# One more exp tile and one step more lag between the score and value matmuls of attention

**Profiler page.** How to read it: one execution, slowest core, us unless ns; L and a number is a source line. 1 busy time by engine, 2 the same in 40 slices (tenths; PEclk the granted TensorE clock), 3 DMA queues, 4 the chain that set the end, 5 groups by cost and what they waited for, 6 DMA issues and landing times.

```text
span 837.4 us, 9709 instructions; the slowest of 8 cores (824.9 to 837.4 us)
## 1 busy us (share of the span) xinstructions
PE 612.2 (73%) x3056; PEld 286.5 (34%) x3056; DVE 412.4 (49%) x694; ACT 405.6 (48%) x585; POOL 40.8 (5%) x67
## 2 busy tenths in 40 slices
PE   0256576648888889888889888764680649999991
PEld 0245454413333333333333333321230534444440
DVE  1555556334444444444444441384887671544543
ACT  0577777527777777877777778021122320000000
POOL 2700000010000000000000000110000000000000
PEclk9975656559989999998998998887885778999996
DMA  8832331079600000000000000697453101234231
GB/s 169 214 133 102 115 138 51 0 115 166 123 1 1 2 0 1 1 1 1 1 1 0 1 1 1 150 171 257 159 193 151 51 1 26 101 144 158 101 140 61
DMA packets 15585, 67.02 MB, mean 80 GB/s; under 512 B 5800, under 2 KB 5808, under 8 KB 9392
## 3 DMA queue, kind: packets, MB, share of 16 engines
q0 software_dynamic: 10624, 32.85, 17.5%
q1 hardware_dynamic: 4912, 33.56, 11.5%
HBM read 65.70 MB, written 16.78 MB: 98 GB/s over the span
## 4 chain that ended last, share of the span: by engine, by line
PE 48%; DVE 23%; DMA 10%; ACT 9%; issue 8%; DVEq 1%; POOL 0%; ACTq 0%; POOLq 0%; SPq 0%
PE psF L1028 14%; PE psO L627 6%; PE psS L641 6%; PE psO L630 6%; PE psS L644 5%; DMA xmid<-xre 2%; DVE woL L614 2%; DVE recB L611 2%; DMA Wt<-wt 2%; DMA wqkva_b<-wqkva 2%; DMA ktwt_b<-ktwt 2%; ACT den_r L673 2%; PE psC L389 2%; DVE st6b L753 2%; DVE st6c L805 2%
## 5 line engine op out<-in xcount | busy, mean ns | idle before, releaser
L649 ACT ACTIVATE eS<-psS 128x1024 bf16<-128x1024 f32 x256 | 247.7, 1021 | 75.1 <-PE psS L644 72.9
L1028 PE MATMUL psF<-Wt,lnT 128*128 128x512 bf16 x512 | 114.2, 385 | 0.7 <-DVE xaT L947 0.7
L627 PE MATMUL psO<-eS,V 128*65 128x512 bf16 x256 | 100.7, 393 | 18.4 <-DVE woL L614 18.4
L641 PE MATMUL psS<-QX,cT 128*128 128x512 bf16 x256 | 102.1, 399 | 6.7 <-ACT eS L649 4.8
L644 PE MATMUL psS<-QX,cT 128*128 128x512 bf16 x256 | 102.4, 400 | 0.0
L630 PE MATMUL psO<-eS,V 128*65 128x512 bf16 x256 | 100.6, 393 | 0.0
L784 PE MATMUL psW<-wo_b,woL 128*128 128x512 bf16 x256 | 67.9, 433 | 32.9 <-DVE xre L797 29.4
L758 ACT ACTIVATE rstdb<-mvb,eps_b 128x1 f32<-128x1 f32 x16 | 4.7, 294 | 152.8 <-DVE mvb L756 152.8
L363 PE MATMUL psP<-ident_b,lnb 128*128 128x128 bf16 x256 | 30.7, 287 | 63.7 <-ACT slab L371 31.8
L1028 PEld LDWEIGHTS psF<-Wt,lnT 128*128 128x128 bf16 x512 | 49.9, 99 | 64.1 <-issue 6.9
L559 DVE CAST QT<-psPr 64x512 bf16<-64x512 f32 x32 | 21.8, 683 | 73.5 <-PE psPr L552 73.5
(11 more groups left out here) (124 smaller groups left out, 744.0 us busy)
## 6 DMA issues: line engine op xcount, KB each, us to landing
xtmp<-x_full SPq DMA_DIRECT2D x16, 1024.0 KB, 5.0
Wt<-wt POOLq DMA_DIRECT2D x16, 512.0 KB, 20.0
xre<-x_full SPq DMA_DIRECT2D x8, 1024.0 KB, 5.6
xmid<-xre POOLq DMA_DIRECT2D x8, 1024.0 KB, 4.6
xre<-xmid SPq DMA_DIRECT2D x8, 1024.0 KB, 4.8
out<-xre POOLq DMA_DIRECT2D x8, 1024.0 KB, 4.2
wo_b<-wo POOLq DMA_DIRECT2D x1, 4096.0 KB, 30.4
wqkva_b<-wqkva POOLq DMA_DIRECT2D x1, 768.0 KB, 18.2
```

Of the source, the lines that this page charges most:

```text
L627: e.matmul(psO[0:65, 0:512], Vsb[kt][:, h * 65:(h + 1) * 65], eS[kb][:, 0:512], start=(kt == 0), stop=(kt == RT_F - 1), skip_group_check=True)
L641: e.matmul(psS[ks][:, 0:512], cT[:, kt * 128:(kt + 1) * 128], QX[hb][:, 0:512], start=True, stop=True)
L649: lambda e, kb=kb, ks=ks: e.activation(eS[kb][:, :], psS[ks][:, 0:1024], AF.Exp, scale=SCALE))
L1028: inst = e.matmul(psF[qb][:, c * 512:(c + 1) * 512], lnT2[q][:, t * 128:(t + 1) * 128], Wt_sb[t][:, c * 512:(c + 1) * 512], start=(t == 0) ...
```

**Timings so far.**

- time, median of 2 runs: 838.52 us (838.21 to 838.84)
- the profiled execution's own time: 838.91 us
- its span, slowest core: 837.4 us (cores 824.9 to 837.4)
- TensorE matmul busy: 612.2 us, 73%
- VectorE busy: 412.4 us, 49%
- ScalarE busy: 405.6 us, 48%
- exps, L649: 256, mean 1021 ns, 247.7 us
- score matmuls, L641 and L644: 512, 204.5 us busy
- value matmuls, L627 and L630: 512, 201.3 us busy
- value matmuls in the chain that ended last: L627 6%, L630 6% of the span

**Computes.**

```python
x = x + layernorm(attention(layernorm(x)))      # x: 4 x 2048 x 2048, float32
x = x + layernorm(ffn(layernorm(x)))            # W (2048 x 2048) + top-2 of 8 LoRA experts
# attention (16 heads, 64 + 64 wide queries and keys, 64 wide values):
attn = jnp.einsum('bhqd,bhkd->bhqk', query_states, key_states) * SOFTMAX_SCALE
attn = jax.nn.softmax(attn.astype(jnp.float32), axis=-1)
out = jnp.einsum('bhqk,bhkd->bhqd', attn, value_states)
out = out.transpose(0, 2, 1, 3).reshape(b, s, NH * V_DIM) @ wo
```

**Change tried.**

`eS` gets a sixth buffer, and the value matmuls stand five tiles behind the scores in place of four. The last five tiles' value matmuls stand at the end of a head. Nothing is added to or taken from the work.

```diff
-            eS = [E2(nc.sbuf_tensor(f"eS{i}", [128, NQ], BF16)) for i in range(5)]
+            eS = [E2(nc.sbuf_tensor(f"eS{i}", [128, NQ], BF16)) for i in range(6)]
...
                 def emit_av(kt):
-                    kb = kt % 5
+                    kb = kt % 6
...
                 for kt in range(RT_F):
-                    kb = kt % 5
+                    kb = kt % 6
...
-                    if kt >= 4:
-                        emit_av(kt - 4)
+                    if kt >= 5:
+                        emit_av(kt - 5)
...
+                emit_av(RT_F - 5)
                 emit_av(RT_F - 4)
                 emit_av(RT_F - 3)
                 emit_av(RT_F - 2)
                 emit_av(RT_F - 1)
```

**Effect.** The changed kernel takes 821.88 us (median; fastest 821.28) against 837.95 us before, measured again beside it. One run of the changed kernel took 846.56 us, with the four cores of one die at a lower granted clock, and is left out of the ratio. The profiled execution took 821.56 us, with spans of 810.2 to 820.0 us by core.

A forecast was written before the change was run, and what follows sets the result against it. The prediction took a head to be bound by a loop through `psO`, the division and TensorE's stream. From 838.5 us it took 7.5 us (6.5 us over 15 boundaries, 1 us at half clock): 831.0 us, range 824 to 837 us.

The forecast's parts named there:

- what limits a head: In attention, a loop through `psO`: last value matmul, division, next head's first value matmul, then TensorE's stream; no engine is full.
- 0.43 us a boundary: Tile 5's scores fit into TensorE's wait at each head boundary, shortening each of 15 by about 0.43 us: 6.5 us.
- 0.8 us of the wait would stay: At each head boundary about 0.8 us of TensorE's wait remains, because filling it would need the sixth tile.
- ScalarE stays off the path: At the head boundary ScalarE, idle 1.79 us before the sixth tile's scores, gets its tile earlier and doesn't limit the head.
- the sum's last term: An estimated two or three head boundaries at half clock save 0.86 us each, giving another 1 us.
- the risk of a slower end (848 us): The changed rhythm lets the clock fall in five more heads, costing 16 us against 6.5 us won: 848 us.
- what a low stretch costs: A half-clock stretch at a head boundary costs about 3 us: some 15 matmuls at 0.43 in place of 0.22 us.

**Why the prediction was wrong.**

**The main cause.** Of the 16 us, 9 are clock and 6.6 are moved work. Before, every third or fourth head had a spell of 6.8 us at 1.2 GHz that cost 2.1 us, 8 to 10 us a core. With TensorE busy in the wait ahead of the first value matmul the spells are rarer and 3.4 us long, and cost 0.4 us each, at most 0.9 us a core in all. It is shown by one kernel: with two spare score matmuls in that wait and no work moved, the kernel before took 831.62 us against 840.11, and had no head near 23 us. Two such matmuls in the dense end of the head, with the wait open, made it 849.71 us against 837.75.

**Right: what limits a head, and 0.43 us a boundary.** The prediction took a head to be a loop through `psO` and the division, with tile 5's scores fitting into the wait. Plain heads went from 20.9 to 20.46 us, and the first value matmul starts 6.15 us behind the start of `den_r` in nearly all heads before and after. With the longer lag kept to the head's start alone the heads were 20.46 us too. Wrong beside it, without a price, was that 0.8 us of the wait would stay: in a plain head the wait for the division went from 1.35 us to 0.40, and 0.36 us of the difference is now the wait of tile 5's scores for an exp.

**Right: ScalarE stays off the path.** Its idle time ahead of the exps fell from 75.1 to 54.7 us with the same busy time. The scores waited a little more for exps (4.8 to 10.1 us), which the forecast left out and which didn't lengthen heads.

**Wrong: the half clock taken as a constant of the kernel.** The step that failed is the sum's last term: it let the boundaries at half clock stay, gave each a saving of 0.86 in place of 0.43 us, and priced that at 1 us. The term was mis-sized: what those heads lost as a whole went away, about 9 us. Nor would a boundary at half clock have saved 0.86 us by itself: before, each of the 32 spells lasted 6.8 us whatever stood in it, so that one pair less, by this working, shortens the rest of the head at full clock, by 0.43 us. The prediction did say that their number was open, but used it only for the risk of a slower end (848 us). The rows it rested on held a hint: the matmuls behind the very wait that was to be filled stood 0.43 us apart. Heads measured one by one would have shown 32 of 104 at 23 us in place of 20.9; that filling the wait would shorten the spells, they would not have shown.

**Wrong in size: what a low stretch costs.** It was put at 3 us; a long head was 2.1 us longer than a plain one, since in the first part of the spell the division sets the pace and not TensorE. What counts is the part behind the first value matmul, about 4 us at half pace.

**How often the clock falls.** The clock's share has two factors, the price of a fall and the number of falls. With one value pair left out at the head's end and the wait open, only 8 of 104 heads went long, at the full price of 2.1 us; with half a value pair left out of the changed kernel, 15 of 104 did, at 0.4 us. So the number changes with a head's length, and not in one direction. The traces show a beat behind it: on each core the distances between one fall and the next in attention are whole multiples of one step, the same in all eight kernels, to 0.002 us, whatever the head's length. On the core with seven falls of that last kernel, falls two heads apart stood 40.96 us apart, while the two heads took 40.92, so that each came 0.04 us later in its head. A head at full price also shifts the heads behind it against that beat: before, the next fall came three or four heads on (once two), with the wait filled and the same plain heads of 20.9 us six or seven heads on. That head length and beat together set the number is worked out from the traces and fits all eight kernels; no run tested it by itself.

**What the runs leave open.** Why the spell is half as long with the wait filled is not shown beyond the fact: 51 of 51 falls 3.3 to 3.7 us behind `den_r` were low for 6.8 us with the wait open, 57 of 57 for 3.4 us with it filled. In the change itself the filled wait alone accounts for nearly all of the 9 us: with the wait filled and heads still of 20.9 us, the 15 heads took 312.4 to 312.8 us, 0.8 to 1.2 us over plain ones, and after the change they were 0 to 0.9 us over.

The Trainium skill, "TensorE: Matmul & The Clock Gate", section "What's actually happening", says that the gate is set by how busy TensorE has lately been, has two levels, and runs on its own count that a kernel's start doesn't reset. On the levels the traces agree: the plain stretches show 1.00 and the low ones 0.50. A free count would make the number of falls depend on a head's length, as the runs show, and the falls of a core do keep a beat of their own, to 0.002 us. Its section "A second HAM failure mode: psum-queue depth-cycling" tells of small idles between groups of matmuls that make the clock swing. By that rule filling a short wait can be worth more than its length, and the traces agree: 0.43 us of work put into a wait of 1.35 us gave about 9 us over 15 boundaries, and no wait of TensorE in this attention was over 1.7 us.

**What to carry to other kernels.**

Where a loop runs at the full clock but some of its rounds are longer, list the rounds' lengths with their granted clock before costing a change: the longer rounds are a price of their own, and filling an idle microsecond ahead of a dense stretch can remove it. Price a low spell by its part in the stretch where TensorE sets the pace: with the wait open half of that part was lost here, and nothing of the part in which the division set the pace. Place decides: two spare matmuls saved about 9 us in the wait and cost 12 us elsewhere. A spare matmul there is also a cheap test of whether the clock or the work order gives a gain.

**What was not expected of the hardware.**

- TensorE's clock fell to half although a plain head keeps it busy for 18 of 20.9 us, without a wait over 1.7 us. In the long heads of before and after it fell 3.3 to 3.7 us behind the start of `den_r`, while the division ran. Only with a spare pair in the dense end did it also fall 5.8 to 6.6 us behind it, at the open wait or just behind it (41 of 52 long heads).
- A fall there cost 2.1 us with a wait of 0.9 us open behind it, and 0.4 us with two matmuls in the wait: the clock was low for 6.8 us in the one case and for 3.4 us in the other.
- Heads of another length had another number of falls: 32 of 104 at 20.9 us, 8 at 20.6 us and 52 at 21.3 us, all three with the wait open. The three kernels differ by a pair of matmuls in the dense end.
- The falls of a core keep a beat of their own: in all eight kernels they lie whole multiples of one step apart, to 0.002 us.
